# Down weights split by ScalarE and VectorE, context products inside the last attention step, and a last expert chunk by halves of tokens

**Profiler page.** The page is one execution under the profiler, slowest core; times in us unless marked ns, Lnnn a source line. Parts: engine busy times, 40 slices in busy tenths (PEclk is TensorE's granted clock), DMA queues, the critical chain, the costliest instruction groups (busy, mean ns, idle before and its releaser), DMA issues.

```text
span 481.2 us, 8198 instructions
## 1 busy us (share of the span) xinstructions
PE 415.0 (86%) x3126; PEld 316.6 (66%) x3128; DVE 330.6 (69%) x768; ACT 245.5 (51%) x458; POOL 113.9 (24%) x134
## 2 busy tenths in 40 slices
PE   3976877999787776999997889999986999999993
PEld 2534644677655555789565755667665789888883
DVE  2499897777779888556567695458734685756555
ACT  1296903656646967566588434555516333523221
POOL 5500005538622451151563000001005310001001
PEclk9989797999999666699999899999988999999998
DMA  6900020000000000000000049810000000000101
GB/s 192 306 33 1 2 74 3 2 3 3 2 1 1 0 2 0 1 0 2 1 1 1 1 61 111 147 55 1 0 1 0 1 1 1 1 0 2 44 1 44
DMA packets 13126, 13.33 MB, mean 28 GB/s; under 512 B 2904, under 2 KB 12448, under 8 KB 12832
## 3 DMA queue, kind: packets, MB, share of 16 engines
q1 hardware_dynamic: 12224, 12.54, 11.5%
q10 hardware_dynamic: 864, 0.27, 0.2%
HBM read 11.56 MB, written 1.05 MB: 26 GB/s over the span
## 4 chain that ended last, share of the span: by engine, by line
PE 64%; DVE 20%; ACT 8%; DMA 3%; issue 3%; POOL 1%; SPq 0%; ACTq 0%; DVEq 0%; POOLq 0%
PE PS L2424 12%; PE PS L2441 6%; PE PS L1979 4%; ACT arena L813 4%; PE PS L2348 4%; PE PS L2084 4%; DVE mx L1400 3%; PE PS L397 3%; PE PS L2125 3%; PE PS L2364 3%; PE PS L2001 3%; PE PS L2052 3%; DMA arena<-mT 2%; DVE mx L1395 2%; PE PS L2094 2%
## 5 line engine op out<-in xcount | busy, mean ns | idle before, releaser
L957 ACT ACTIVATE PT<-PS 128x512 f32<-128x512 f32 x96 | 53.5, 595 | 35.9 <-PE PS L2052 35.8
L2424 PE MATMUL PS<-arena_r 128*128 128x512 f32 x264 | 66.0, 399 | 2.2 <-ACT xT L813 2.2
L2424 PEld LDWEIGHTS PS<-arena_r 128*128 128x128 f32 x264 | 49.2, 193 | 12.2 <-issue 2.6
L693 POOL TENSOR_SCALAR va<-mv 128x4 f32<-128x4 f32 x11 | 5.2, 475 | 195.9 <-DVE mv L1216 195.9
L813 ACT ACTIVATE arena<-PS 96x1024 bf16<-96x1024 bf16 (+6 forms) x59 | 42.2, 767 | 15.7 <-PE PS L1979 6.1
L1395 DVE TENSOR_REDUCE mx<-PS 128x4 f32<-128x512 f32 x32 | 21.9, 685 | 22.9 <-PE PS L2020 22.9
L2001 PE MATMUL PS<-masks,ident 128*128 128x512 bf16 x80 | 30.8, 386 | 5.8 <-DVE mx L1400 2.7
L2441 PEld LDWEIGHTS PS<-arena_r 128*128 128x128 f32 x264 | 34.4, 191 | 1.8 <-DVE arena_r L1773 0.2
L1400 DVE TENSOR_REDUCE mx<-PS 128x4 f32<-128x1024 f32 (+1 forms) x32 | 35.0, 1092 | 0.6 <-PE PS L2035 0.6
L1979 PE MATMUL PS<-ident,arena 128*96 128x128 bf16 x416 | 28.1, 229 | 8.1 <-ACT arena L813 4.7
L2441 PE MATMUL PS<-arena_r 128*128 128x256 f32 x264 | 35.0, 283 | 0.0
(11 more groups left out here) (247 smaller groups left out, 949.8 us busy)
## 6 DMA issues: line engine op xcount, KB each, us to landing
arena<-in_L_ffn_w SPq DMA_DIRECT2D x16, 176.0 KB, 10.4
arena<-in_L_ffn_w SPq DMA_DIRECT2D x2, 1024.0 KB, 10.3
arena<-in_L_ffn_w SPq DMA_DIRECT2D x2, 704.0 KB, 6.7
arena<-in_fside_BxS2xS SPq DMA_DIRECT2D x1, 1024.0 KB, 12.2
out<-x SPq DMA_DIRECT2D x4, 256.0 KB, 2.2
x<-in_x SPq DMA_DIRECT2D x1, 768.0 KB, 9.1
arena<-in_L_attn_Wq SPq DMA_DIRECT2D x2, 256.0 KB, 4.5
arena<-in_L_attn_Wo SPq DMA_DIRECT2D x2, 256.0 KB, 6.1
```

The costliest lines, as they stand in the source:

```text
L957: nc.scalar.activation(PT[:, n % 2, 512 * j:512 * (j + 1)], bank(3 + j), ACT.Exp, scale=NEG_SCALE)\
L2424: last = mm(bank(2 * (n % 2) + gu), wp[c][:, gu, c_ * P:(c_ + 1) * P], xp[5][:, c, blk * 512:(blk + 1) * 512], start=(step == 0 and c == 0 ...
```

**Starting point.**

- median of 3 runs: 480.86 us (477.39 to 483.25)
- the profiled execution, its own time: 483.25 us
- its span: 481.2 us
- TensorE busy: 415.0 us (86%)
- VectorE busy: 330.6 us (69%)
- ScalarE busy: 245.5 us (51%)
- GpSimd busy: 113.9 us (24%)
- mean granted TensorE clock: 0.932

**Reference program.**

```
x = _layernorm(x + _L1_attn_ref(x, ...))            # 16 heads, window of 64 and 4 sinks
x = _layernorm(x + _L1_xattn_ref(x, ctx_1024, ...)) # x_m = x @ attention^T, attention from the context alone
x = _layernorm(x + _L1_ffn_ref(x, gate_w, w1, w2))  # 8 experts, the best 2 of each token
...
act = _silu(g) * u
expert_out = jnp.einsum('eti,ehi->eth', act, w2)
out = jnp.einsum('eth,te->th', expert_out, combine)
```

**Modification.** It touches layer 1 from step 4 of its attention on, in four ways.

- The last expert chunk (21) is gated, split and handed to TensorE by halves of 256 tokens (`last_halves`).
- The six groups of down-weights: ScalarE makes the high part alone, VectorE subtracts it from PSUM into the low part (`m2_low`); PT is not used, and GpSimd has no part in it. VectorE also makes the first pair's low part of the experts' input (`low_x(5, 0, 2)`).
- `transpose_x(4, 0, 2)` moves into round 14 of the attention loop, `context(0)` and `context(1)` into round 15. The 12 groups of up-weights go into six rounds, two in each, and none into rounds 14 and 15.
- Two down-weight groups stand before the last transposes of the attention's output, two after its projection, two after the turned x; `logits(0)` stands before `up(0)`, `combine(0)` before `context(2)`; and banks, waits and VectorE's order are changed to go with it.

```diff
...
@@ -367,7 +365,7 @@
             bank_ = k % 2 if k in BESIDE else 2 + k % 2 if k >= NG2 else k % 4
-            eng_ = "act" if k >= NG2 or k in SHARED else "dve" if k in BESIDE or k % 2 else "act"
+            eng_ = "act" if k in SHARED else "dve" if k >= NG2 else "dve" if k in BESIDE or k % 2 else "act"
             before = [j for j in range(k) if PLAN[j][0] == bank_]
@@ -400,14 +398,14 @@
                 srcs, dst, rows, cols, half, need = G[k]
-                if PLAN[k][1] == name:
+                if (PLAN[k][1] if need != "m2" else "act") == name:
                     eng.wait_ge(wt_done, k + 1)
-                        copy(dst[0], src)
-                        dst = dst[2]
-                    copy(dst, src).then_inc(wt_act if name == "act" else wt_dve, 1)
+                        copy(dst[0], src).then_inc(m2_high, 1)
+                    else:
+                        copy(dst, src).then_inc(wt_act if name == "act" else wt_dve, 1)
@@ -437,7 +435,9 @@
                 return 3
-            return b if stage == 4 and b < 2 else 6 + b % 2
+            if b < 2 and stage >= 4:
+                return b if stage == 4 else 4 + b
+            return 6 + b % 2
@@ -457,7 +457,8 @@
                 return 0, 0
-            return lo + (hi - lo) * slot // (LAG * NG), lo + (hi - lo) * (slot + 1) // (LAG * NG)
+            slots = LAG * NG if L == 0 else LAG * NG - 2
+            return min(hi, lo + (hi - lo) * slot // slots), min(hi, lo + (hi - lo) * (slot + 1) // slots)
@@ -781,15 +782,6 @@
             inverse_deviations(3, 2)
-            for b in range(2):
-                bs = slice(b * S, (b + 1) * S)
-                pool.wait_ge(xT_ready, turned(5, b))
-                alone(pool.tensor_tensor(xL[5][:, :, bs], xT[:, :, bs], xH[5][:, :, bs].bitcast(F32), ALU.subtract),
-                      x_low0)
-            for k in range(NG2, len(G)):
-                pool.wait_ge(wt_act, PLAN[k][2])
-                high, low, full = G[k][1]
-                alone(pool.tensor_tensor(low, full, high.bitcast(F32), ALU.subtract), mw2_low)
             inverse_deviations(4, 2)
@@ -978,9 +970,11 @@
                             copy_OT(L, step - LAG - 1)
+                        if L == 1 and step == STEPS - 1 and g == 2:
+                            evac_xT(4, 0, 2)
+                copy_outputs(L, B * NG - 1)
                 if L == 1:
-                    evac_xT(4, 0, 2)
-                copy_outputs(L, B * NG - 1)
+                    evac_groups(act, copy, NG2, NG2 + 2, "act")
                 copy_OT(L, B - 1)
@@ -1131,8 +1125,9 @@
-            evac_groups(act, copy, NG2, len(G), "act")
+            evac_groups(act, copy, NG2 + 2, NG2 + 4, "act")
             evac_xT(5, 0, 2)
+            evac_groups(act, copy, NG2 + 4, len(G), "act")
@@ -1156,7 +1151,12 @@
                     high_part(0)
-                if n >= 1:
+                if n == 2 * EC - 1:
+                    act.wait_ge(am_read, n - 2)
+                    for k in range(2):
+                        act.wait_ge(Ms["am"], n + 1 + k)
+                        copy(amP[:, n % 3, 0, k * S:(k + 1) * S], am[:, n % 2, k * S:(k + 1) * S]).then_inc(Ms["high"], 1)
+                elif n >= 1:
                     high_part(n)
@@ -1459,6 +1459,13 @@
+            def m2_low(lo, hi):
+                for k in range(NG2 + lo, NG2 + hi):
+                    _, (high, low), rows, cols, _, _ = G[k]
+                    dve.wait_ge(m2_high, k - NG2 + 1)
+                    v.tensor_tensor(low, bank(PLAN[k][0], cols, 0, rows), high.bitcast(F32), ALU.subtract).then_inc(wt_dve, 1)
             def evac_parts(lo, hi):
@@ -1516,15 +1523,17 @@
                     context_residual(0)
+                    context_residual(1)
                 if L == 0:
                     weight_maxima(0)
+                if L == 1:
+                    norm_stats(4, 0)
                 divide_outputs(L, B * NG - 1)
                 if L == 1:
-                    context_residual(1)
-                    norm_pair(4, 0)
+                    m2_low(0, 2)
+                    norm_apply(4, 0)
                 if L == 0:
@@ -1532,6 +1541,8 @@
                 attention_residual(L, B - 1)
+                if L == 1:
+                    m2_low(2, 4)
                 if L == 0:
@@ -1773,6 +1784,36 @@
+            def last_halves():
+                n = 2 * EC - 1
+                dve.wait_ge(Ms["gu"], n + 1)
+                dve.wait_ge(Ms["parts"], n - 1)
+                def half(t, k):
+                    return t[:, n % 2, k * S:(k + 1) * S]
+                def times_gate(k):
+                    v.tensor_tensor(half(um, k), bank(2 * (n % 2) + 1, S, k * S), GB[:, 512 + k * S:512 + (k + 1) * S], ALU.mult)\
+                        .then_inc(Ms["um"], 1)
+                def times_silu(k):
+                    dve.wait_ge(Ms["um"], n + 1 + k)
+                    dve.wait_ge(Ms["sg"], n + 1)
+                    v.tensor_tensor(half(am, k), half(sgm, k), half(um, k), ALU.mult).then_inc(Ms["am"], 1)
+                def low_half(k):
+                    dve.wait_ge(Ms["high"], n + 1 + k)
+                    v.tensor_tensor(amP[:, n % 3, 1, k * S:(k + 1) * S], half(am, k),
+                                    amP[:, n % 3, 0, k * S:(k + 1) * S].bitcast(F32), ALU.subtract).then_inc(Ms["parts"], 1)
+                times_gate(0)
+                times_silu(0)
+                times_gate(1)
+                low_half(0)
+                times_silu(1)
+                low_half(1)
             def outputs(blk):
@@ -1784,14 +1825,19 @@
-            norm_pair(3, 2)
+            norm_stats(3, 2)
+            low_x(5, 0, 2)
+            m2_low(4, len(G) - NG2)
+            norm_apply(3, 2)
             router(0)
                     low_part(n - 1)
+                    last_halves()
+                    continue
                 gated(n)
-                if 1 <= n < 2 * EC - 1:
+                if n >= 1:
                     low_part(n - 1)
...
@@ -2134,8 +2179,15 @@
                             exp_scores(step - LAG, g, n)
+                        if L == 1 and step == STEPS - 1 and g == 3:
+                            pe.wait_ge(Xs["attT"], B)
+                            context(0)
                         if n >= 1:
                             values(n - 1)
+                        if L == 1 and step == STEPS - 1 and g == 2:
+                            transpose_x(4, 0, 2)
+                        if L == 1 and step == STEPS - 1 and g == 3:
+                            context(1)
                         if step < B:
@@ -2151,16 +2203,12 @@
                             output_rows(n - 1)
-                if L == 1:
-                    transpose_x(4, 0, 2)
-                    pe.wait_ge(Xs["attT"], B)
                 values(B * NG - 1)
-                if L == 1:
-                    context(0)
                 output_rows(B * NG - 1)
                 if L == 1:
-                    context(1)
+                    pe.wait_ge(a["on"], B * NG - 1)
+                    pe_groups(pe, NG2, NG2 + 2)
                 transpose_outputs(B - 1)
@@ -2417,7 +2465,7 @@
-                        pe.wait_ge(x_low if blk else x_low0, B + 2 if blk else 2)
+                        pe.wait_ge(x_low, B + 2 * blk + 2)
                     for gu in range(2):
@@ -2429,10 +2477,9 @@
                 blk, c_ = n // EC, n % EC
-                pe.wait_ge(Ms["parts"], n + 1)
+                pe.wait_ge(Ms["parts"], n + 1 if tiles.start == 0 else n + 2)
                 if n == 0:
                     copied_out(pe, len(G))
-                    pe.wait_ge(mw2_low, len(G) - NG2)
                 if c_ == 0:
@@ -2445,14 +2492,15 @@
-            pe_groups(pe, NG2, len(G))
+            pe_groups(pe, NG2 + 2, NG2 + 4)
             transpose_x(5, 0, 2)
+            pe_groups(pe, NG2 + 4, len(G))
+            logits(0)
             up(0)
-            logits(0)
             up(1)
             transpose_x(4, 2, 4)
+            combine(0)
             context(2)
-            combine(0)
             context(3)
```

More of the change, by code:

```diff
@@ L355, in post_ln_decoder_two_layers @@
             group([m2n[:, r, c::EC] for c in range(c0, c0 + n) for r in range(2)],
[L356 removed]
+                  [m[:, c0:c0 + n, :].rearrange("p a b -> p (a b)") for m in (mw2H, mw2L)], P, n * 256, False, "m2")
         LOADS = {"l0": 16 * 3, "wo0": 16, "f": 16, "c": 16, "w1": 16, "w2": 16, "l1": 16 * 5, "xw": 32, "gate": 16,
@@ L1844, in transpose_x @@
                     elif stage == 4:
-                        pe.wait_ge(xT_ready, turned(5, b - 2))
+                        pe.wait_ge(out_read, 16)
                     elif stage == 5 and b < 2:
-                        pe.wait_ge(out_read, 16)
+                        pe.wait_ge(A[1]["pT"], 3 * B * NG)
                     elif stage == 5:
```

6 lines of the change are left out of this document (1 added, 5 removed).

**Effect.** The kernel now needs 1.5% less time.

The changed kernel took 473.1 us in the median of four runs (470.63 to 477.04), the one before 479.48 in four (477.39 to 483.25). The ratio is 0.985, 95% interval 0.980 to 0.990. I had forecast 475.0, with a range of 470.5 to 480. The gain is clear of the noise and smaller than 2%. The profiled execution took 473.77 us; its span is 472.1.

The account below looks back on a forecast made before the run. TensorE was taken as the bound, busy 415.0 us, 86% of the span. Terms 7.1 + 0.2 - 1.5 = 5.8 us, off the median 480.86, gave 475.1, forecast as 475; range 470.5 to 480.

Parts of the forecast that it names:

- Step 1: Attention loop: 4.33 us of products move in, turned x waits 0.35 us for the last up-weights, loop ends at 352.2.
- Rival C: Attention loop: TensorE waits for VectorE's split, 1.32 us in each of six rounds; slower, 484.5 us; chance 0.06.
- B: VectorE becomes the bound: six rounds 0.3 us over, router keeps 6.84; 2.5 us gain left, 478.4 us; chance 0.19.
- Steps 2 and 3: Behind the loop: output_rows(15) waits 0.6 us for ScalarE's copy, then TensorE idles 1.5 us for division 15.
- Steps 4 and 5: Projection to logits: down-weight waits shrink from 1.6 to 0.2 us, TensorE idles 1.1 us, logits start at 363.5.
- step 10: TensorE's clock: one slow stretch, on the projection and the groups behind it, costing 1.5 us.
- Step 6: Logits, two chunks and turned x end at 371.6; up(0)'s low part from VectorE is ready in time at 365.1.
- Step 7: VectorE's router: 5.4 us instead of 6.84 with GpSimd's subtractions gone; TensorE waits 1.2 us.
- Step 8: Combine, context(2) and context(3): up(2) at 376.75 against 383.83, 7.1 us earlier, all at full clock.
- Step 9: The last chunk (21) by halves: the gate was on the edge, so 0.2 us won at most.
- rival A: No slow stretch of TensorE's clock: 7.3 us gain, 473.6 us; chance 0.33.
- A change ahead of step 4: Sign of being wrong: something ahead of step 4 of layer 1's attention, where the changed code begins, changes its time.

Follow-up runs that it names:

- after_more: The changed kernel run again without edit; ratio to before 0.983, stretch from round 8 to up(2) 58.3 us with no half clock.
- before_again: The kernel before, run again without edit; stretch from round 8 to up(2) 65.3 us, 6.8 us of it at half clock.
- no_halves: The changed kernel with the last chunk gated whole as before; ratio to before 0.989, up(2) to end 97.4 us.
- gpsimd_late: The changed kernel with low parts back on GpSimd and ScalarE, GpSimd's subtractions waiting for VectorE's norm of pair 2 and 3; ratio to before 0.994, stretch 65.6 us.
- gpsimd_lows: The changed kernel with the low parts given back to GpSimd and ScalarE's double copies; ratio to before 1.001, stretch 65.7 us.
- loop_back_more: Second run of the changed kernel with turned x, context products and up-weights placed as before, division 15 between the two sums; ratio to before 0.989, stretch 60.5 us.
- divide_first: The changed kernel with VectorE's division 15 ahead of the statistics of stage 4; ratio to before 0.984, stretch 58.0 us.
- pool_load: The changed kernel with six idle GpSimd subtractions of 128x512 added beside VectorE's router; stretch 67.7 us, one run.
- after_again: The changed kernel run again without edit; ratio to before 0.989, stretch from round 8 to up(2) 61.0 us.

**Why the prediction was right.**

The forecast was 5.8 us by a sum. The four profiles of the changed code have 61.0, 61.0, 58.3 and 59.9 us in the stretch, 60.1 in the mean, against 65.5 for before's two: 5.4 us, and 0.2 for the halves make 5.6. The medians differ by 6.4, 5.9 and 8.2 us on the three occasions; what they have beyond 5.6 I cannot place. That the forecast was 475 and the median 473.1 is mostly luck of the base: the kernel before came out at 479.48 and not at 480.86, which is 1.4 of the 1.9 us. Step by step:

- Step 1, the loop: the wait for the last up-weights was to be 0.35 us and is 0.3; the loop ends 34.1 us behind the start of round 8 (347.99 - 313.88), and 352.2 - 318.09 is 34.1. VectorE did not become the bound. Rival C fell here, and the loop's part of B.
- Steps 2 and 3: 0.6 and 1.5 us of idle were forecast, 0.5 and 1.3 came. I counted from the next possible start, the profile from the modelled end. Some of my start times in steps 3 and 4 are 0.1 to 0.2 us later than their terms add up to; this changes nothing behind them that matters.
- Steps 4 and 5: the waits on down-weights vanished, the logits' wait of 1.1 is 0.7. The logits came 48.0 us behind round 8, not 45.4, because of the clock (step 10): in after_more, without half clock, it is 45.2.
- Step 6 held: low_x was ready in time and up(0) never waited for it.
- Step 7, the router: 5.4 us forecast, 5.36 measured; TensorE waited 0.9 where I had 1.2. The profile of before_again has GpSimd's price in the old order at 2.2 us (7.5 less 5.4), where I took 1.4 from the first.
- Step 8: up(2) at 58.7 us behind round 8 with the full clock. after_more, without half clock, has 58.3. The sum of 7.1 us for the full clock was right to 0.4 (65.7 - 58.3 = 7.4). It counts on both slow stretches of before, some 3.1 us of it, going away.
- Step 9: 0.2 us, measured by no_halves.
- Step 10, the clock, is the term that was mis-sized for the profiled execution. I took one slow stretch at 1.5 us. Four profiles of this code (the changed kernel's three and no_halves) had 6.8, 6.8, 0 and 3.4 us at half clock. It cost 61.0 - 58.3 = 2.7 us where it was 6.8 and 59.9 - 58.3 = 1.6 where it was 3.4. Both my forecast and rival A occur, and a dearer case that I had not listed. In the mean of the four it cost 1.8 us, near my 1.5, which is luck: the single cases run from 0 to 2.7.

The first profile alone would have flattered the change: its 9.1 us of span are 4.7 in the stretch, 0.2 behind it and 4.2 ahead of it, and the last are chance. Two things that I had said would show are not in it: one slow stretch, where there were 6.8 us of half clock, and up(2) at 377 to 378. On the old clock its 61.0 us put up(2) at 379.1. A change ahead of step 4 was one of my signs of being wrong, and it came; the repeats show that it was the spread of the same code.

Where my reasoning was thin is step 7. I priced GpSimd's disturbance at what the old trace showed of it, 1.4 us. That was its price in the old order, where it missed the norm and overlapped only the head of the router. In the new order it would have been about 5.2 us (gpsimd_late's router, 10.5 less 5.4 us). The difference from norm to router, 13.2 less 6.6, overstates it, since the router of gpsimd_lows would have waited about 1.2 us for the logits even without GpSimd: they ended at 364.4, and an undisturbed norm would have at 363.2. The forecast is unharmed, since the change takes GpSimd out in the same step. But it misses what matters most about the change: moving the low parts from GpSimd to VectorE is not one of several small savings; without it the rest gains nothing in the stretch as it stands, 1 to 1.4 us at equal half clock (65.7 less 1.1 to 1.6, against 65.5 for before; an estimate), and 0 to 0.6% by the ratios. And the move of the context products into the loop, the edit that I gave the most room, was as the change makes it worth 0 to 0.6 us by the stretch: the wait of 2.1 us which it removed came back as 0.3, 0.5 and 1.3. What I had missed is that the wait of 1.3 is this change's own doing. Division 15 need not stand behind the statistics, and with it ahead of them the move is worth 2.5 us (loop_back_more against divide_first, one profile of each).

**What to carry to other kernels.**

Price a disturbance between two engines at the place where the new order puts it, not where the old trace shows it: the same GpSimd work cost VectorE's router 1.5 and 2.2 us in one order and about 5.2 in another. A wait that is removed by moving work ahead shows up again in the order of the next engine; look there for the one instruction that the long engine needs first (here a division of 0.45 us behind statistics of 1.8). And where the clock wanders, compare a stretch between two fixed instructions, at equal half-clock time, instead of spans.

**What the runs showed of the hardware.**

- A norm instruction of VectorE (128x256, one SBUF tensor and two per-partition scalars) is held up by GpSimd's subtractions as badly as products with two SBUF tensors: four of them took 5.5 us instead of 1.4, in gpsimd_lows and in pool_load. In both, each one started 0.01 to 0.05 us ahead of a subtraction and ended 0.15 us behind it. I had looked only for the products.
- The half-clock time in one and the same stretch of code was 0, 3.4 or 6.8 us in the profiles, up to 10.3 in variants with longer waits, and 13.6 in pool_load. In the changed kernel's first profile it began 0.15 us behind the end of the wait of 1.3 us for division 15, in after_again 1.3 and in no_halves 1.9 us behind the same wait, and in after_more, whose six waits are the same within 0.1 us, not at all.
- Half clock cost half its length or less: 3.4 us of it cost 1.6, and 6.8 us cost 2.7, by one profile without any (58.3 us). That TensorE's waits for the other engines cover a part of it is likely and not shown.
